# Slot scatters and late key loads moved into the attention groups; expert tiles stored by GpSimd; bias products spread between the output rows

### What is the reference?

```python
def attention(x):                        # per core: 2048 of 4096 rows as queries
    q, k, v = x @ Wq.T + bq, x @ Wk.T + bk, x @ Wv.T + bv      # 16 heads of 64
    q, k = rope(rmsnorm(q)), rope(rmsnorm(k))
    scores = einsum('bqhd,bkhd->bhqk', q, k)
    pattern = square(scores / 64) * causal                      # no softmax
    z = einsum('bhqk,bkhd->bqhd', pattern, v)
    return x + z @ Wo.T

def ffn(x):                              # 8 experts, the 2 best of each row
    gate = softmax(top-2 of (x @ gate_w.T + gate_b))
    return sum over the 2 experts e of gate[e] * (x @ expert_w[e] + expert_b[e])

xn  = layernorm(x)                       # x is 4 x 4096 x 1024, float32
out = x + attention(xn) * silu(ffn(xn))
```

### Which lines change?

The 32 slot scatters move from the projection stage into the first 32 attention groups, one in each, and the read-back of the table moves to group 44; the first two row gathers are issued in group 60. SyncE issues the first key and query loads at the first key tile of the last projection group, and the waits for key stores with the loads of keys 3 and 4 move from ahead of the groups to groups 8 and 20. Expert tiles are stored by GpSimd's queue. The bias products of rows 0 and 1 open the last window, now 240 to 316, and each later one stands two rows ahead of its output row; the first gather of rows 0 to 11 is a plain one, and VectorE adds the bias product to the gathered sum after the second. Silu follows that addition. Gathers and loads behind the last expert tile are issued in another order.

```diff
@@ -19,8 +19,7 @@
 WE_BASE = 16512
 
 CH_FROM, CH_TO = 88, 206
-B_FROM, B_TO = 208, 222
-O_FROM, O_TO = 234, 316
+O_FROM, O_TO = 240, 316
 ROWS_IN = 12
 
 T_COST, MM_COST, PAIR_FIXED, PAIR_COL = 0.58, 0.2275, 0.055, 0.000417
@@ -154,10 +153,11 @@
             chunks.append(("T", k + 1, 0))
         chunks.append(("H", k, 1))
     NLAST = len(chunks)
-    chunks += [("B", rc, half) for rc in range(ROWS_IN) for half in range(2)]
-    NBIAS = len(chunks)
+    chunks += [("B", rc, half) for rc in range(2) for half in range(2)]
     for rc in range(ROWS_IN):
         chunks += [("O", rc, 0), ("O", rc, 1)]
+        if rc + 2 < ROWS_IN:
+            chunks += [("B", rc + 2, 0), ("B", rc + 2, 1)]
         if rc >= 3 and rc + 9 < RCO:
             chunks += [("B", rc + 9, 0), ("B", rc + 9, 1)]
     NCH = len(chunks)
@@ -175,8 +175,8 @@
         else:
             pieces += [(c, 0, 3, False), (c, 3, 6, False), (c, 6, KI, True)]
     NP = len(pieces)
-    stage = [(p[0] >= NLAST) + (p[0] >= NBIAS) for p in pieces]
-    windows = [(CH_FROM, CH_TO), (B_FROM, B_TO), (O_FROM, O_TO)]
+    stage = [int(p[0] >= NLAST) for p in pieces]
+    windows = [(CH_FROM, CH_TO), (O_FROM, O_TO)]
 
     def plan():
 
@@ -208,7 +208,7 @@
 
         at = [([], []) for _ in range(NB + LAG // 2)]
         done = 0
-        credit, left, todo = [0.0] * 3, [], []
+        credit, left, todo = [0.0] * 2, [], []
         for s, (lo, hi) in enumerate(windows):
             left.append(2 * (hi - lo))
             todo.append(sum(t == s for t in stage))
@@ -243,7 +243,9 @@
                 if ends:
                     by_a = max(act, pe + 0.3) + (1.02 if kind == "T" else 0.69)
                     by_v = max(dve, pe + 0.3) + (0.69 if kind == "T" else 0.75)
-                    chunk_who[c] = "A" if by_a < by_v and kind != "O" else "V"
+                    chunk_who[c] = "A" if (
+                        by_a < by_v and kind != "O" and
+                        (kind != "B" or k >= ROWS_IN)) else "V"
                     if chunk_who[c] == "A":
                         act = by_a
                         freed["C", c] = by_a + 0.1
@@ -327,10 +329,10 @@
 
     silu_at = {}
     for rc in range(ROWS_IN):
-        silu_at.setdefault(group_of[chunk_no[("O", rc, 0)]], []).extend(
-            [rc + 2] * (rc + 2 < ROWS_IN) + [rc + 3] * (rc + 3 >= ROWS_IN))
-    for rc in range(2):
-        silu_at.setdefault(group_of[NBIAS] - 1, []).insert(rc, rc)
+        silu_at.setdefault(group_of[chunk_no["B", rc, 1]] + 1, []).append(rc)
+        if rc + 3 >= ROWS_IN:
+            silu_at.setdefault(group_of[chunk_no["O", rc, 0]],
+                               []).append(rc + 3)
     silu_at.setdefault(group_of[NCH - 1] + 1, []).extend(
         range(ROWS_IN + 3, RCO))
     last_xn_at = {group_of[chunk_no["O", rc, 1]]: [rc + 2] for rc in (10, 11)}
@@ -621,12 +623,6 @@
                 E.wait_ge(s_vout[2], 16 * (RC // 2 // 3))
             else:
                 E.wait_ge(s_vm, 2 * RC)
-
-        def wait_sum_free(E, rc):
-            if rc >= 12:
-                E.wait_ge(s_pr, rc - 11)
-            else:
-                E.wait_ge(s_mh, 2 * NTILE)
 
         def y1_half(rc, half):
             return y1[rc][:, half * 512:(half + 1) * 512]
@@ -693,6 +689,11 @@
                 g, kind, q = tiles[n]
                 if kind == "K" and 4 * g + 8 + q < RC:
                     load_x(E, 4 * g + 8 + q)
+                if tiles[n] == (NG - 1, "K", 0):
+                    wait_first_stores(E)
+                    load_kv(E, 0)
+                    for u in range(4):
+                        load_q(E, u)
                 if kind != "V":
                     m = int(n_kq[n]) - 1
                     if kind == "K":
@@ -717,36 +718,18 @@
                                 "w p c -> p w c"),
                             in_=vst[j % 3].rearrange("p (w c) -> p w c", w=C2)
                         ).then_inc(s_vout[j % 3], 16)
-                    if g == NG - 1 and q == 0:
-                        wait_first_stores(E)
-                        load_kv(E, 0)
-                        for n in range(4):
-                            load_q(E, n)
                     if g == NG - 1 and q == 1:
                         E.wait_ge(s_tr, RC)
                         load_kv(E, 1)
-                        E.wait_ge(s_var, NKQ)
-                        E.wait_ge(s_kst[0], 16 * (NKQ // 4))
-                        load_kv(E, 2)
                     if g + 1 < NGO:
                         store_xn(E, 4 * g + 4 + q)
                     if q == 3 and g + 2 < NG:
                         load_rope(E, g + 2)
-                    if g == NG - 2 and q == 3:
-                        E.wait_ge(s_sca, 16 * 2 * RCO)
-                        E.dma_start(
-                            out=sidx[:, :].rearrange("p (k o) -> p k o", o=2),
-                            in_=slot_d.rearrange("(k p) o -> p k o", p=128)
-                        ).then_inc(s_sid, 16)
-
-
-            for i in range(1, 4):
-                E.wait_ge(s_kst[i], 16 * (NKQ // 4))
-            E.wait_ge(s_vout[1], 16 * (RC // 2 // 3))
-            load_kv(E, 3)
-            wait_projections(E)
-            E.wait_ge(s_vm, 2 * RC)
-            load_kv(E, 4)
+
+
+            E.wait_ge(s_var, NKQ)
+            E.wait_ge(s_kst[0], 16 * (NKQ // 4))
+            load_kv(E, 2)
             copy_at = {100 + 8 * rc: rc for rc in range(ROWS_IN)}
             for b in range(len(chunk_at)):
                 if b - 1 in z_of and z_of[b - 1] < NZ:
@@ -758,11 +741,23 @@
                 for ld in range(C2 // 2 + 1, NL):
                     if z_at[kv_after(ld)] + 1 == b:
                         load_kv(E, ld)
-                for c in sum(chunk_at[b - 1], []) if b >= 1 else []:
-                    if chunks[c][0] == "H" and chunks[c][2] == 1:
-                        store_rows(E, chunks[c][1])
                 for rc in freed_at.get(b, []):
                     load_xc(E, rc + 4)
+                if b == 8:
+                    for i in range(1, 4):
+                        E.wait_ge(s_kst[i], 16 * (NKQ // 4))
+                    E.wait_ge(s_vout[1], 16 * (RC // 2 // 3))
+                    load_kv(E, 3)
+                if b == 20:
+                    wait_projections(E)
+                    E.wait_ge(s_vm, 2 * RC)
+                    load_kv(E, 4)
+                if b == 44:
+                    E.wait_ge(s_sca, 16 * 2 * RCO)
+                    E.dma_start(
+                        out=sidx[:, :].rearrange("p (k o) -> p k o", o=2),
+                        in_=slot_d.rearrange("(k p) o -> p k o", p=128)
+                    ).then_inc(s_sid, 16)
                 if b in copy_at:
                     rc = copy_at[b]
                     E.dma_start(out=out_d[rc * 128:(rc + 1) * 128, :],
@@ -1191,7 +1186,7 @@
                 E.copy(xsT[k % 2], p.bitcast(BF16)).then_inc(s_ca, 1)
             elif kind == "B":
                 E.wait_ge(s_mb, biases.index((k, half)) + 1)
-                wait_sum_free(E, k)
+                E.wait_ge(s_pr, k - 11)
                 E.copy(y1_half(k, half), p).then_inc(s_ca, 1)
             else:
                 E.wait_ge(s_mh, 2 * k + half + 1)
@@ -1218,7 +1213,11 @@
                          ).then_inc(s_xr, 1)
 
         def act_silu(E, rc):
-            E.wait_ge(s_g2[rc % 12], 16 * (rc // 12 + 1))
+            if rc < ROWS_IN:
+                for half in range(2):
+                    wait_chunk(E, chunk_no["B", rc, half])
+            else:
+                E.wait_ge(s_g2[rc % 12], 16 * (rc // 12 + 1))
             E.activation(y1[rc], y1[rc], AF.Silu).then_inc(s_sil, 1)
 
         def scalar_program(E):
@@ -1541,8 +1540,13 @@
                 E.tensor_copy(xsT[k % 2], p.bitcast(BF16)).then_inc(s_cv, 1)
             elif kind == "B":
                 E.wait_ge(s_mb, biases.index((k, half)) + 1)
-                wait_sum_free(E, k)
-                E.tensor_copy(y1_half(k, half), p).then_inc(s_cv, 1)
+                if k < ROWS_IN:
+                    E.wait_ge(s_g2[k], 16)
+                    E.tensor_tensor(y1_half(k, half), p, y1_half(k, half),
+                                    ALU.add).then_inc(s_cv, 1)
+                else:
+                    E.wait_ge(s_pr, k - 11)
+                    E.tensor_copy(y1_half(k, half), p).then_inc(s_cv, 1)
             elif kind == "O":
                 E.wait_ge(s_mo, 2 * k + half + 1)
                 E.wait_ge(s_xr, k + 1)
@@ -1664,14 +1668,15 @@
             s, i = ((s_g1, rc), (s_g2, RCO + rc))[second]
             if second:
                 E.wait_ge(s_g1[rc % 12], 16 * (rc // 12 + 1))
-            else:
+            elif rc >= ROWS_IN:
                 for half in range(2):
                     wait_chunk(E, chunk_no["B", rc, half])
+            add = ({"compute_op": ALU.add} if second or rc >= ROWS_IN else {})
             E.indirect_dma_start(
                 out=y1[rc], out_offset=None, in_=y_d[:, :],
                 in_offset=bass.IndirectOffsetOnAxis(
```

(61 more changed lines are left out.)

### Where does the old version spend its time?

The page is one execution under the profiler, slowest core; times in us unless marked ns, Lnnn a source line. Parts: engine busy times, 40 slices in busy tenths (PEclk is TensorE's granted clock), DMA queues, the critical chain, the costliest instruction groups (busy, mean ns, idle before and its releaser), DMA issues.

```text
span 1151.3 us, 20752 instructions; the slowest of 8 cores (1137.8 to 1151.3 us)
## 1 busy us (share of the span) xinstructions
PE 950.9 (83%) x5784; PEld 352.1 (31%) x5784; DVE 673.0 (58%) x1037; ACT 670.4 (58%) x823; POOL 415.6 (36%) x360
## 2 busy tenths in 40 slices
PE   1819999999987844588899999999899968888875
PEld 0404444445443411122333333333222112222222
DVE  2538898898864534366646554444325653775583
ACT  2334646455534224588776666666467577878860
POOL 3325556555588921011111111101004164222565
PEclk9959999999998968698899999999898598999987
DMA  9982634526644999599756565556545999957961
GB/s 185 225 204 84 192 110 157 171 96 172 175 85 87 101 224 192 126 202 193 171 175 197 163 209 172 188 190 188 179 158 133 290 246 245 244 132 175 217 112 73
DMA packets 99881, 196.81 MB, mean 171 GB/s; under 512 B 14888, under 2 KB 50856, under 8 KB 99584
## 3 DMA queue, kind: packets, MB, share of 16 engines
q1 hardware_dynamic: 74128, 131.45, 38.3%
q0 software_dynamic: 25504, 63.78, 30.3%
q10 hardware_dynamic: 144, 0.26, 0.1%
HBM read 163.21 MB, written 63.77 MB: 197 GB/s over the span
## 4 chain that ended last, share of the span: by engine, by line
PE 53%; DMA 16%; issue 8%; DVE 8%; ACT 6%; SPq 5%; POOL 3%; DVEq 0%; ACTq 0%; POOLq 0%
PE ps L997 13%; PE ps L925 9%; PE ps L944 9%; PE ps L812 9%; PE ps L858 6%; DMA s_we<-yslots,s_idx 5%; DMA kvsp<-s_sb 4%; PE ps L960 4%; ACT s_sb L1182 3%; DMA yslots<-s_sb 2%; DVE s_we L1328 2%; DMA xnrows<-s_sb 2%; PE ps L982 2%; DMA zsp<-s_sb 1%; POOL slots L1761 1%
## 5 line engine op out<-in xcount | busy, mean ns | idle before, releaser
L1182 ACT ACTIVATE s_sb<-ps 128x1024 bf16<-128x1024 f32 (+3 forms) x451 | 399.3, 931 | 159.1 <-PE ps L925 154.6
L925 PE MATMUL ps<-s_sb 64*128 64x512 bf16 (+3 forms) x1232 | 197.5, 372 | 60.8 <-ACT s_sb L1182 31.3
L944 PE MATMUL ps<-s_sb 128*64 128x512 bf16 (+3 forms) x1232 | 187.2, 386 | 30.6 <-ACT s_sb L1204 25.3
L812 PE MATMUL ps<-s_we 128*128 128x512 bf16 x768 | 177.4, 386 | 8.5 <-DVE s_sb L1374 6.9
L997 PE MATMUL ps<-s_we,s_sb 128*128 x624 | 169.8, 386 | 2.2 <-issue 1.2
L1528 DVE CAST s_sb<-ps 128x1024 bf16<-128x1024 f32 x76 | 93.0, 1223 | 77.3 <-PE ps L925 75.4
L858 PE MATMUL ps<-s_we 128*128 128x512 bf16 x512 | 124.4, 400 | 6.5 <-DVE s_we L1328 6.5
L1530 DVE TENSOR_TENSOR s_sb<-s_sb 128x1024 bf16<-128x1024 bf16 (+3 forms) x189 | 117.7, 623 | 20.0 <-DVE s_sb L1520 0.5
L1657 POOL DMA_INDIRECT s_sb<-xnrows,s_sidx x39 | 38.1, 977 | 253.0 <-PE ps L982 234.9
L925 PEld LDWEIGHTS ps<-s_sb 64*128 64x128 bf16 x1232 | 53.5, 94 | 205.8 <-issue 200.2
L1328 DVE SCALAR_TENSOR_TENSOR s_we<-ps,s_bkT,s_we 128x512 f32<-128x512 f32 x128 | 88.0, 744 | 35.8 <-ACT s_sb L1153 25.8
(11 more groups left out here) (130 smaller groups left out, 934.8 us busy)
## 6 DMA issues: line engine op xcount, KB each, us to landing
s_we<-x SPq DMA_DIRECT2D x44, 512.0 KB, 10.4
s_we<-we POOLq DMA_DIRECT2D x16, 1024.0 KB, 17.3
s_sb<-kvsp SPq DMA_DIRECT2D x8, 2048.0 KB, 13.0
s_sb<-kvsp SPq DMA_DIRECT2D x8, 1536.0 KB, 9.9
yslots<-s_sb SPq DMA_DIRECT2D x20, 512.0 KB, 3.5
yslots<-s_early SPq DMA_DIRECT2D x19, 512.0 KB
s_we<-rope SPq DMA_DIRECT2D x8, 1024.0 KB, 10.5
kvsp<-s_sb SPq DMA_DIRECT2D x32, 256.0 KB
```

The source lines that it names most:

```text
L812: mm = E.matmul(ptri[n % 3][:, eo * 512:(eo + 1) * 512], w[c // 4][:, c % 4 * D + ki * 128: c % 4 * D + ki * 128 + 128], xnT[g % 2][:, ki ...
L925: mm = E.matmul(bank(slot[i][0] + u)[:, off:512], kv[load_of[n]][64 * u:64 * u + 64, at:at + 128], qT[n % 4][64 * u:64 * u + 64, off:512], ...
L944: mm = E.matmul(pz[64 * u:64 * u + 64, off:512], kv[load_of[n]][:, at + u * 64:at + u * 64 + 64], pat[i % NPAT][:, u * 512 + off:(u + 1) * ...
L1182: E.activation(both_heads(pat[i % NPAT], off), pair(i, off), AF.Square).then_inc(s_act, 1)
```

### How long did it take before?

| what | value |
|---|---|
| time, median of 3 runs | 1150.35 us (1148.89 to 1150.52) |
| the profiled execution's own time | 1153.18 us |
| its span, slowest core (core 1) | 1151.3 us |
| spans of the eight cores | 1137.8 to 1151.3 us |
| mean granted TensorE clock, core 1 | 0.917 |
| TensorE busy | 950.9 us (83%) |
| VectorE, ScalarE busy | 673.0, 670.4 us (58% each) |
| GpSimd busy | 415.6 us (36%) |
| chain that ended last | PE 53%, DMA 16%, issue 8%, DVE 8%, ACT 6%, SPq 5%, POOL 3% |

### What did the forecast say?

Idle or slow TensorE time at four places was taken to bound the kernel: 24, 9, 11 and 7 us make 51, less about 11 of new costs, so 1150 - 40 = 1110 us, range 1088 to 1132.

### Did it help?

Change in run time: -1.5%.

The changed kernel takes 1131.61 us (median of 4 runs, 1129.71 to 1138.23) against 1150.43 us: the ratio is 0.9847, 95% interval 0.9823 to 0.9871, about 18 us less. Executions in which one half of the chip's cores ran longer at a lower granted clock are left out of every ratio. The forecast was 40 us less, 1110 us; the range reached to 1132 and just holds the time. The gain is clear of the noise, but smaller than the 2% from which a change is called faster here; the forecast had given such an outcome 0.03.

The account below looks back on a forecast made before the run.

Parts of the forecast that it names:

- all new costs together: Scatters beside masks in the first 32 groups, expert-tile stores on GpSimd, denser last stage with VectorE sums: about 11 us lost.
- 33 us won early: Gains forecast before the experts: 24 us at the start of attention and 9 us in the projections.
- Start of attention: TensorE's waits of 12.8 and 23.2 us shrink through earlier loads and result store; 8 and 16 us, 24 in all.
- projections: While slot scatters run, GpSimd is busy and TensorE partly idle; taking the scatters out should return 9 us.
- Bias stretch: From 880 to 920 us, 24 crowded bias products run at clock 0.55; spread, they leave it alone: about 11 us.
- first sums: First gathered sums hold ScalarE, and through it TensorE, 10.0 us; freed gathers and later output rows return 7 us.
- the strongest way to slower: GpSimd waits for each expert tile before next row gather: 1.5 us on 39 tiles, 58 us, 1168 us; slower 0.07.

### Why the forecast held its direction and missed its size

**The main cause.** The 32 slot scatters, issued in the first 32 attention groups, slow the DMA traffic of that stretch, and with it attention and the expert weights. With the slot table read in 128 packets, the first expert product came at 565.0 us with the scatters and at 530.8 us without them (the same work, on rows of zeros): they cost 34 us where the change put them. Of these, 29.5 us are lost by the end of attention's 14th unit (a unit is the work behind one stored result; 544.9 against 515.4 us). The last 1 MB weight block is issued only when attention has come far enough, 30 us later for that reason, and lands after 37.6 in place of 33.6 us.

The scatters and the weight blocks leave through the same GpSimd DMA queue. There a 2048-byte packet took 332 ns on average in the changed kernel in place of 213 ns without scatters, and the queue moved 3.88 MB in 60 us in place of 6.50 MB. But SyncE's queue, with the keys, queries and results, was slowed as well: 4.36 MB in place of 5.81 MB, and 84 packets longer than 1 us in place of 7. So sharing a queue is not shown to be the reason; all of them share the 16 DMA engines. Nor is it shown how much of the 29.5 us is DMA: GpSimd is busy about 1 us with each scatter. No wait of TensorE from 385 to 500 us is put down to GpSimd, but some of ScalarE's and VectorE's there have no known releaser.

In the projection stage the scatters cost less. Little else was in their queue there: from 300 to 395 us before the change it moved 515 packets of 2048 bytes, and these too took 326 ns on average, against 217 ns in the changed kernel, whose scatters come later. With scatters and long read put back there, all else changed, the first expert product came at 554.0 us, 23 us behind the run without scatters, and the ratio to the kernel before went from 0.985 to 0.971, some 16 us. This step of the forecast failed: it charged the scatters only as work beside the masks, inside 11 us for all new costs together, gave nothing for what they do to other transfers, and took it that 33 us won early would reach the end.

**The wait that the trace showed was a symptom.** The largest new wait, 26.4 us of TensorE behind a result store, came from the read-back of the slot table: SyncE's next DMA took 32.5 us to issue. Moved to ScalarE's queue, the read took 67 us and GpSimd waited 37 us for it; cut from 4992 to 128 packets, it took 6.7 us, and TensorE then waited 17 us for weights. In all three forms the experts start at 565 to 577 us, beside 567.7 us before the change. When removing a wait brings nothing, something else behind it was already late.

**Start of attention and projections, forecast 24 and 9 us.** The forecast had TensorE's waits at the start of attention shortened by earlier loads and a freed result store, and the projections sped up by taking the scatters out of GpSimd's way. Both mechanisms were right and the sum was low: the waits of 12.8 us for query tiles and 23.2 us for a result store are gone, TensorE is busy 30.00 of 30 us in the projection stretch where it was 20.71, attention starts 28 us earlier, and the third unit of attention ends 40 us earlier (429.9 against 470.2 us). None of it reached the expert products.

**Bias stretch and first sums, forecast 11 and 7 us.** The forecast had the bias products, once spread, leave TensorE's clock alone, and the wait for the first gathered sums go. The last stage put back alone took the ratio from 0.985 to 0.998, about 15 us where 18 stood, and part of the costs was meant for it too. The 11 us does not follow from its own reason: a quarter of the 37.59 us that TensorE was busy is 9 us. The granted clock from 880 to 920 us, where the bias products were crowded, was 0.55 before with TensorE busy 37.59 of 40 us, and 0.57 with the last stage put back. After the change it is 0.97 there, and 0.86 and 0.97 in the stretches from 914 to 950 and from 950 to 1060 us, over which the bias products now spread. The 10 us wait for the first gathered sums went, and returned with the old stage. How the 15 us split between the two was not tried, so the clock is seen to recover but its price is not shown.

**Expert tiles stored by GpSimd, forecast as a cost and as the strongest way to slower.** The sign was wrong: put back to SyncE, the stores cost 1.1%, about 13 us. The forecast feared that GpSimd, waiting in order for each expert tile, would issue the next row gather late. It did wait, up to 7.1 us for a tile between 780 and 890 us, but no row of TensorE's waits in the expert stage is put down to a gather. In SyncE's order a store stood behind waits for results and 2 MB key loads: with the stores put back, one issued right behind such a load took 13.6 us to land, where GpSimd's took about 4 us in the median, and VectorE waited 13.2 us for stores.

The sum, in the mean of the eight cores: the 33 us forecast for the early stretch became 3 us more until the first expert product (564.2 against 561.5 us). The expert products take 9 us less (297.4 against 306.5 us), and with the stores put back they take 306.1. The rest takes 13 us less (264.5 against 277.6 us), and with the last stage put back 276.4. That makes 19 us, beside the 18 of the measured ratio. What inside a scatter makes the packets beside it slower was not tried. The Trainium skill, page "DMA: Bandwidth & Descriptors", section "Queues, rings and completion order", says that a DMA's semaphore increment lands only after all earlier writes of that engine, across its queues; each small scatter brings such increments, but no run here shows that this is the reason.

### What carries over to other kernels?

Before moving small transfers out of the way of one engine, list what else the DMA engines carry at the new place and which of it the next stage waits for: beside 32 small scatters the queue of large blocks moved 40% less in 60 us, and another engine's queue 25% less. After removing a wait, look at the milestone behind it (here the first expert product) and not at the wait. A table read in 8-byte pieces pays by the piece beside a busy queue, whoever of the two engines tried issues it.

### What did the hardware show?

- Two queues with work moved packet for packet: 2619 of 8 bytes and 2619 of the weight blocks' in 40 us, and equal within one packet in each 5 us of it. From 555 to 565 us, as the last blocks landed, it was 1434 against 416.
- 32 indirect scatters, 512 packets of 64 bytes and 15 ns each, left the median packet of the weight blocks beside them at 172 ns, but 170 of 2822 took over 1 us, against 11 of 4627 without scatters; in the other busy queue it was 84 of 3379 against 7 of 5194.
- A DMA behind a read of 4992 pieces kept SyncE 32.5 us at its issue, and with it every later store; issued by ScalarE, which had no DMA behind it, the same read took 0.38 us of its queue to issue and 67 us to land.
- 24 bias products with 8 rows each, crowded into 14 groups, went with a granted clock of 0.50, the lower of its two levels (1.2 of 2.4 GHz), from 885 to 915 us although TensorE was busy 29.4 of these 30 us; with 32 of them spread from 914 to 1064 us, it was 0.86 at first and then 0.97. What in the crowding lowers it was not tried apart.
